# One-hot blocks of the fetched node tiles divided between VectorE and ScalarE in a graph layer's edge sums

**Profile.** One profiled execution on the slowest core, in us unless ns is written; L12 is line 12 of the kernel. 1 busy time (PEld: TensorE's weight loads), 2 busy tenths in 40 slices (PEclk: granted clock), 3 DMA queues, 4 the chain that ended last, 5 costly groups with the idle time before them and its releaser, 6 DMA issues.

```text
span 1713.9 us, 26839 instructions
## 1 busy us (share of the span) xinstructions
PE 1328.4 (78%) x7381; PEld 1207.9 (70%) x7381; DVE 1048.9 (61%) x2851; ACT 908.7 (53%) x1515; POOL 1261.8 (74%) x1330
## 2 busy tenths in 40 slices
PE   2005677869889988997889888888898898889847
PEld 1005577869778877886778777877787787778746
DVE  6997477756565556555555565555556556555547
ACT  4995333346555555555555555555555555555514
POOL 7677777777777777777777777777777777777770
PEclk9999977679998999999999999999999999999978
DMA  6112344432222222222322222222222222322251
GB/s 120 24 25 65 113 130 127 126 90 65 66 72 74 66 65 65 65 65 65 79 72 65 65 65 65 65 71 75 65 65 65 65 65 65 81 71 65 59 115 41
DMA packets 86857, 125.65 MB, mean 73 GB/s; under 512 B 28796, under 2 KB 38763, under 8 KB 85463
## 3 DMA queue, kind: packets, MB, share of 16 engines
q0 software_dynamic: 41984, 45.50, 15.0%
q1 hardware_dynamic: 43109, 78.08, 14.5%
q10 hardware_dynamic: 1650, 1.04, 0.3%
HBM read 121.09 MB, written 3.42 MB: 73 GB/s over the span
## 4 chain that ended last, share of the span: by engine, by line
POOL 68%; issue 23%; DVE 6%; PE 2%; DMA 1%; POOLq 1%; SPq 0%; DVEq 0%
POOL ring L572 65%; DVE early L881 4%; POOL early_x L538 2%; PE psum L1354 1%; PE psum L1355 1%; DMA sums<-in_dst 0%; DMA ring<-node_table,e_src 0%; POOLq L569 0%; SPq L370 0%; DVE e_dst L794 0%; POOLq L570 0%; DVE sums L1076 0%; DVE least L770 0%; DVE most L771 0%; PE psum L1272 0%
## 5 line engine op out<-in xcount | busy, mean ns | idle before, releaser
L572 POOL DMA_INDIRECT ring<-node_table,e_src x1184 | 1130.8, 955 | 360.8 <-issue 360.5
L1293 PE MATMUL psum<-table_hi,node_hot 128*128 128x462 f32 x1792 | 690.9, 386 | 0.0
L1293 PE MATMUL psum<-table_lo,node_hot 128*128 128x462 f32 x1792 | 676.5, 378 | 0.0
L1272 PE MATMUL psum<-ring 128*128 128x120 f32 x2368 | 345.3, 307 | 197.7 <-DVE ring L1087 187.5
L1272 PEld LDWEIGHTS psum<-ring 128*128 128x128 f32 x2368 | 319.1, 216 | 229.3 <-DVE ring L1087 216.2
L696 ACT ACTIVATE node_hot<-early,minus_ids 128x256 fp32r<-128x256 f16 x896 | 370.0, 493 | 14.5 <-DMA early<-key_rows 9.2
L1293 PEld LDWEIGHTS psum<-table_hi,node_hot 128*128 128x128 f32 x1792 | 347.3, 194 | 38.6
L1293 PEld LDWEIGHTS psum<-table_lo,node_hot 128*128 128x128 f32 x1792 | 345.3, 193 | 39.0
L961 DVE TENSOR_TENSOR psum<-e_w,ring 128x8 f32<-128x8 f32 x148 | 27.7, 187 | 485.6 <-DMA ring<-node_table,e_src 485.5
L662 ACT ACTIVATE ring<-attr 128x512 f32<-128x512 f32 x148 | 93.2, 630 | 421.5 <-DVE attr L964 421.5
L699 ACT ACTIVATE node_hot<-node_hot,ones 128x1792 fp32r<-128x1792 f32 x128 | 229.5, 1793 | 4.2
(11 more groups left out here) (160 smaller groups left out, 751.4 us busy)
## 6 DMA issues: line engine op xcount, KB each, us to landing
attr<-in_edge_attr SPq DMA_DIRECT2D x73, 512.0 KB
ring<-node_table,e_src POOLq DMA_INDIRECT x1184
src_all<-in_src SPq DMA_DIRECT2D x8, 1024.0 KB
early<-key_rows SPq DMA_DIRECT2D x32, 256.0 KB, 3.9
early<-in_edge_attr SPq DMA_DIRECT2D x64, 128.0 KB
early<-in_edge_attr SPq DMA_DIRECT2D x16, 256.0 KB, 2.7
early_x<-degree_rows SPq DMA_DIRECT2D x2, 1568.0 KB, 15.8
early_x<-in_x,early_idx POOLq DMA_INDIRECT x128
```

Of the source, the lines that this page charges most:

```text
L572: nc.gpsimd.indirect_dma_start(out=feat[:, u, j, D:BLOCK], out_offset=None, in_=table, in_offset=bass.IndirectOffsetOnAxis(ap=e_src[:, c + ...
L1272: last = nc.tensor.matmul(to[:, 0:3 * WINDOW], features[:, j, 0:2 * D], hots[:, j].rearrange("p k n -> p (k n)"), start=(j == 0), stop=(j ...
L1293: last = nc.tensor.matmul(pick_ps[k % 2], node_hot[:, k, a], part[:, a * SPLIT:(a + 1) * SPLIT].rearrange("p b c -> p (b c)"), start=a == ...
```

**Old kernel.**

| what | before |
|---|---|
| time, median of 3 (range) | 1719.06 us (1718.15 to 1719.92) |
| the profiled execution: its own time, its span | 1715.68 us, 1713.9 us |
| TensorE matmul busy, share of the span | 1328.4 us (78%) |
| GpSimd | 1261.8 us (74%) |
| VectorE | 1048.9 us (61%) |
| ScalarE | 908.7 us (53%) |
| chain that ended last: GpSimd, issue, VectorE | 68%, 23%, 6% |
| granted TensorE clock, 900 to 1400 us | 0.96 |

**Reference program.**

```python
xs = x[src]
deg_w = jnp.maximum(seg(edge_weights), 1.0)
norm = edge_weights / jnp.sqrt(deg_w[src] * deg_w[dst])
gcn = seg(norm[:, None] * xs) @ Wgcn + bgcn
sage = x @ Wsage_s + seg(xs) / deg_c[:, None] @ Wsage_n + bsage
agg_w = seg(edge_weights[:, None] * xs)
...
eop = seg(edge_weights[:, None] * jax.nn.relu(xs + edge_attr)) @ Wedge + bedge
...
x = _layernorm(x + mixed, axis=-1)
```

**Change tried.** VectorE makes blocks 0 to 3 of the seven, by comparing the keys with the node numbers for equality; ScalarE keeps blocks 4 to 6 with squares and a relu, which now covers three blocks. VectorE makes its blocks at the end of a slot for the slot that follows. TensorE and the loads of the keys wait for both engines through a new semaphore. The constants `ids` and `minus_ids` are both made by GpSimd at the start, and VectorE's last turn is written out behind the loop.

```diff
 ROUNDS = PICKED // TURN_CHUNKS
 PLAIN = 1
+LOW_A = 4
 ROUND = 1.5 * 2.0 ** 23
...
         assert EARLY * TILES * D - CHUNK >= HEAD * TILES * D
 
+        ids = sb("ids", [P, SPLIT])
         minus_ids = sb("minus_ids", [P, SPLIT])
...
         key_loaded = [sem(f"key_loaded{k}") for k in range(TURN_CHUNKS)]
         key_bias_set, key_row_step = sem("key_bias_set"), sem("key_row_step")
-        node_far, node_hot_made, picked = sem("node_far"), sem("node_hot_made"), sem("picked")
+        low_hot_made, node_far, node_hot_made, picked = sem("low_hot_made"), sem("node_far"), sem("node_hot_made"), sem("picked")
         pick_taken, pick_summed = sem("pick_taken"), sem("pick_summed")
...
                     if begun:
                         sp.wait_ge(node_hot_made, (v * PICKED + c - 1) * 4 + 1)
+                        sp.wait_ge(low_hot_made, (v * PICKED + c - 1) * 4 + 1)
                     sp.dma_start(key_all[:, k * CHUNK:(k + 1) * CHUNK], key_rows[bass.ds(c * CHUNK, CHUNK)].rearrange(
...
             nc.gpsimd.iota(iota_b[:], [[1, NT]], base=0, channel_multiplier=0,
                            allow_small_or_imprecise_dtypes=True).then_inc(consts, 1)
-            nc.gpsimd.iota(minus_ids[:], [[-1, SPLIT]], base=0, channel_multiplier=-SPLIT,
+            nc.gpsimd.iota(ids[:], [[1, SPLIT]], base=0, channel_multiplier=SPLIT,
                            allow_small_or_imprecise_dtypes=True).then_inc(consts, 1)
...
                                    allow_small_or_imprecise_dtypes=True).then_inc(consts, 1)
                     nc.gpsimd.iota(minus_mid[:], [[0, 1]], base=-(NT // 2), channel_multiplier=-NT,
+                                   allow_small_or_imprecise_dtypes=True).then_inc(consts, 1)
+                    nc.gpsimd.iota(minus_ids[:], [[-1, SPLIT]], base=0, channel_multiplier=-SPLIT,
                                    allow_small_or_imprecise_dtypes=True).then_inc(consts, 1)
...
             act.sem_inc(node_hot_made, 1)
             act.sem_inc(rows_spread, 1)
-            act.wait_ge(consts, 9)
+            act.wait_ge(consts, 10)
             with act.Fori(0, n_pass) as v:
...
                     act.wait_ge(key_loaded[k], (v * ROUNDS + s + 1) * 16)
                     act.wait_ge(picked, made * 2 + 2)
-                    for a in range(SPLIT):
+                    for a in range(LOW_A, SPLIT):
                         last = nc.scalar.activation(to[:, :, a], keys_of[k][:, tile:tile + 2], ACT.Square, bias=minus_ids[:, a:a + 1])
                     last.then_inc(node_far, 1)
                     act.wait_ge(node_far, made + 1)
-                    nc.scalar.activation(to, to.bitcast(F32), ACT.Relu, bias=ones[:, 0:1], scale=-2.0).then_inc(node_hot_made, 1)
+                    nc.scalar.activation(to[:, :, LOW_A:], to[:, :, LOW_A:].bitcast(F32), ACT.Relu, bias=ones[:, 0:1], scale=-2.0).then_inc(node_hot_made, 1)
 
...
             dve.sem_inc(added_g, 1)
             dve.sem_inc(pick_taken, 2)
+            dve.sem_inc(low_hot_made, 1)
             nc.vector.memset(zero[:], 0.0).then_inc(zero_ready, 1)
...
                             last.then_inc(pick_summed, 1)
 
+                def hot_nodes(s, k, p):
+
+                    made = v * (2 * UNITS) + (s * TURN_CHUNKS + k) * SLOTS + p
+                    to = node_hot[:, 2 * (p % 2):2 * (p % 2) + 2]
+                    dve.wait_ge(key_loaded[k], (v * ROUNDS + s + 1) * 16)
+                    dve.wait_ge(picked, made * 2 + 2)
+                    for a in range(LOW_A):
+                        last = nc.vector.tensor_scalar(to[:, :, a], keys_of[k][:, 2 * p:2 * p + 2], ids[:, a:a + 1], None, ALU.is_equal)
+                    last.then_inc(low_hot_made, 1)
+
                 def unit_features(n, c, half):
...
                     add_sums(acc_g, first, added_g)
 
-                def turn(s, begun=True):
+                def turn(s, begun=True, following=True):
                     for m in range(TURN_CHUNKS * SLOTS):
...
                         if m == 0 and not begun:
                             add_early(EARLY - 1, EARLY - LAG + 1)
+                            dve.wait_ge(rows_spread, v * 32 + 1)
+                            hot_nodes(s, 0, 0)
                         if r:
...
                         if r == 2 and (begun or m > SLOTS):
                             add_unit(2 * c - 1, c - 1, i * UNROLL + u - LAG + 1)
+                        if r < SLOTS - 1:
+                            hot_nodes(s, m // SLOTS, r + 1)
+                        elif m < SLOTS:
+                            hot_nodes(s, 1, 0)
+                        elif following:
+                            hot_nodes(s + 1, 0, 0)
 
...
                 early_step(EARLY_STEPS - 1)
                 turn(0, begun=False)
-                with dve.Fori(1, ROUNDS) as s:
+                with dve.Fori(1, ROUNDS - 1) as s:
                     turn(s)
+                turn(ROUNDS - 1, following=False)
                 for i in range(LATE_STEPS - PLAIN, LATE_STEPS):
...
                     pe.wait_ge(table_split, 2)
                     pe.wait_ge(early_added, v * EARLY + EARLY + 1)
+                    pe.wait_ge(low_hot_made, v * (2 * UNITS) + n * 2 + k // 2 + 2)
                     pe.wait_ge(node_hot_made, v * (2 * UNITS) + n * 2 + k // 2 + 2)
```

**Estimate beforehand.** GpSimd's back-to-back gathers were taken to bound the kernel, with ScalarE's relief off the path. Gathers stretched by 0.2 us in each of 128 slots add 26 us to 1719.06: 1745 us, range 1717 to 1782.

**Effect.** The edit cost 1.6% of the run time.

The changed kernel takes 1747.09 us, the median of 8 runs (1745.02 to 1749.71), against 1718.93 us for the kernel before beside it. The ratio is 1.0163, with a 95% interval of 1.0151 to 1.0174: slower by 28.2 us, or 1.6%. That is clear of the noise, but less than the 2% from which two times are called different here. The profiled execution took 1746.47 us; its span is 1744.6 us.

What follows compares the result with a forecast made beforehand.

Steps and rivals of the forecast that it cites:

- GpSimd's issue of gathers sets the pace: GpSimd issues gathers one after another, each 955 ns busy plus about 0.3 us issue; eight make a slot of about 10 us.
- ScalarE's relief is worth nothing: ScalarE, busy 53% of the span, loses four of seven squares and part of the relu per slot; nothing waited for it.
- the comparisons fit as work: On VectorE, four comparisons per slot cost some 1.0 to 1.3 us, against 3.3 us of waiting per chunk.
- their form would stretch the gathers: VectorE's one-source memory-to-memory operation stretches the gather under it, to 1.07 or 1.41 us against 0.94 us undisturbed.
- The size, 0.2 us per slot: Gather time lost per slot, estimated from early-step losses of 0.13 to 0.47 us; over 128 slots, 26 us.
- four short operations were said to leave gaps: VectorE's four shorter comparisons per slot hold the memory for longer in all, but with gaps between them.
- the objection, named beside the forecast: Comparisons may fall where gathers don't need the memory, or from 16-bit keys not hold it: 1719 us; same had 0.24.

Runs made afterwards that it cites:

- the four other kernels: Changed kernel with one comparison input in PSUM, 1719.67 us; without comparisons after two slots, 1720.07; two blocks on VectorE, 1724.76; six blocks, 1769.8.

**Why the prediction was right.**

The forecast was 1745 us, and 1747.09 was measured, against 1718.93 before. The main cause is the form of VectorE's new comparisons: one-source comparisons from SBUF to SBUF hold up GpSimd's gathers (the indirect DMAs that fetch the nodes' rows), and the gathers set the pace. The forecast's steps, one by one:

- **That GpSimd's issue of gathers sets the pace: right.** In every kernel that ran, the gathers' busy time and the time moved together. From before to the changed kernel the gathers' sum rose by 28.9 us and the span of the same profiled execution by 30.7 us, while VectorE still waited 427 us for their rows; in the four other kernels the two rises agree within 0.6 us.
- **That ScalarE's relief is worth nothing: right, and shown.** With the relief kept and the comparisons left out after the first two slots, the kernel took 1720.07 us against 1720.09 us before. ScalarE's busy time fell by a third in the changed kernel (908.7 to 595.7 us), but neither the gathers nor what followed them waited for it.
- **That the comparisons fit as work: right, and shown.** Four were put at 1.0 to 1.3 us and took 1.13 us where nothing disturbed them. The same four in a longer form, 1.41 us, with the node numbers read from PSUM instead, cost nothing: 1719.67 us.
- **That their form would stretch the gathers: right, and this is the main cause.** Taking only that form away took the gathers back from 979 to 955 ns on the mean, and the kernel from 1747 to 1720 us.
- **The size, 0.2 us per slot: right on the mean, by luck** (28.2 us over 128 slots are 0.22 us). It was taken from two gathers of the early steps that lost 0.13 and 0.47 us under a comparable operation. But the picture behind it was not right: four short operations were said to leave gaps. For a gather that is held they leave none: each is 0.34 us long and the next begins 0.26 us after it began. A held gather ends some 0.13 or 0.82 us after the last of the four, and loses 0.60 us on the mean. Against that stood the objection, named beside the forecast, that the comparisons may fall where a gather doesn't need the memory. For most slots it was right in the outcome: of 128 runs of comparisons only 46 held a gather. In the other 82 the gathers kept their pace, or nearly, but in 57 of them VectorE's run was longer than undisturbed (up to 1.41 us instead of 1.13).

That the two errors nearly cancelled is luck: 46 slots of 0.60 us come to 27.7 us, and 128 of 0.2 us to 26. With six comparisons per slot the same reasoning, by which a run longer than the 1.25 us from gather to gather would hold one in nearly every slot, gave 1796 us, and 1769.8 us was measured, in one run, with 45 gathers held by 128 runs of comparisons.

The rule of who ends when could have been read before the change. Of the early gather that lost 0.47 us (327.23 to 328.64 us) this is the operation beside it, which ended at 327.83 us, 0.81 us ahead of the gather:

```profile
327.14 0.69 DVE L980 TENSOR_SCALAR early<-early 128x1024 f32<-128x1024 f32 x1
```

The other one ended 0.12 us behind its operation. These are the two distances of the changed kernel, or nearly.

The chances fit less well than the time. 0.70 stood on slower and 0.24 on the same; by a limit of 2% both the forecast (1.5% above before) and the measured time (1.6%) are the same, and only the direction bears the larger chance out.

The Trainium skill, page "SBUF — State Buffer", section "Who interferes with whom", has it that the order of issue decides who blocks, and that a VectorE operation with at most one SBUF input, outside the two-port modes, does not contend with GpSimd. Both agree with the runs here: the first with the runs that grew from 1.13 to 1.36 us while the gathers stayed at 0.95 us, the second with the 955 ns of the gathers beside comparisons that have one input in PSUM. A slot of the changed kernel with such a longer run (start, duration):

```profile
1604.94 0.94 POOL L577 DMA_INDIRECT ring<-node_table,e_src  x1 [0.30 <-issue]
1605.42 1.36 DVE L1021 TENSOR_SCALAR node_hot<-early,ids 128x256 fp32r<-128x256 f16 x4
1606.19 0.95 POOL L577 DMA_INDIRECT ring<-node_table,e_src  x1 [0.30 <-issue]
```

Open in part: the form without loss differs in two things, an input in PSUM and two inputs instead of one, and no run was made to tell them apart. The trace of the kernel before says something, though with other operations. Operations with two inputs, both in SBUF, stretched all 64 gathers that began 0.03 to 0.30 us behind their start, to between 0.96 and 1.44 us, and each ended 0.81 or 0.82 us after the operation; with one of the two inputs in PSUM (128x455), 74 such gathers kept 0.94 to 0.95 us. So two inputs alone do not spare a gather near its start. A pair of each (start, duration), the free one last:

```profile
1027.50 0.42 DVE L1020 TENSOR_TENSOR early<-early 128x256 f32<-128x256 f32 x1
1027.60 1.14 POOL L572 DMA_INDIRECT ring<-node_table,e_src  x1 [0.30 <-issue]
...
1024.96 1.16 DVE L999 TENSOR_TENSOR early<-psum,digit_hot 128x455 f32<-128x455 f32 x2
1025.10 0.95 POOL L572 DMA_INDIRECT ring<-node_table,e_src  x1 [0.30 <-issue]
```

**What to carry to other kernels.**

Where GpSimd issues gathers without a pause, look at which VectorE operations run beside it before counting their busy time: an operation of 359 ns on the mean cost the kernel 28 us over 512 uses, and the same comparison at 413 ns cost nothing. If a one-source comparison from SBUF to SBUF falls among gathers, try a two-input form with one input in PSUM. Not every one-source operation holds a gather: beside the kernel before's `TENSOR_REDUCE` (128x455, SBUF to SBUF, 0.62 us), 15 gathers that began 0.04 to 0.18 us behind its start kept 0.94 to 0.95 us. In this pair the gather begins in the second of two reductions:

```profile
382.61 1.15 DVE L1003 TENSOR_REDUCE early<-early 128x65 f32<-128x455 f32 x2
383.33 0.95 POOL L572 DMA_INDIRECT ring<-node_table,e_src  x1 [0.30 <-issue]
```

And before work is moved off an engine, see whether anything that sets the pace waits for it: here nothing did, so even the form without loss gained nothing: 1719.67 against 1720.09 us.

**What the runs showed of the hardware that was not expected.**

- One-source comparisons from SBUF to SBUF that follow each other closely act on a held gather as one. It goes on only after the last: with four it ended 0.13 us after a run of 1.13 us, with six 0.13 us after a run of 1.66 us. The Trainium skill, page "SBUF — State Buffer", section "A bandwidth-pool intuition that's wrong (but worth ruling out)", gives about 115 ns from VectorE's end; the trace agrees for gathers that began ahead of the run, and not for those of the next point, which had 0.82 us to go.
- A gather seems to be held at two places, near its start and near its end. One that began 0.03 us after the run's start still had 0.82 us to go after the run (1.92 us in all); one that began 0.17 us ahead had 0.13 us to go (1.43 us in all). One that began 0.77 us after the start of a run of 1.13 us was not held at all (0.95 us).
- Who is held depends on some tenths of a microsecond: in the kernel with six comparisons per slot, the gathers kept 0.94 and 0.95 us in one slot while VectorE's run took 2.01 us, and in another a gather took 1.96 us while the run took 1.66 us.
